# Value strips and divided sums turned by VectorE in 32x32 blocks, with new orders in the slots

### What is the reference?

```python
attn = jax.nn.softmax(jnp.where(allowed, scores, -jnp.inf), axis=-1)   # allowed: j <= i and i - j < 64
ctx = jnp.einsum('bhqk,bhkd->bhqd', attn, v)
ctx = ctx.transpose(0, 2, 1, 3).reshape(b, s, D_OUT)
x = _layernorm(x + jnp.einsum('bso,po->bsp', ctx, w_out) + b_out)
logits = jnp.einsum('bsh,he->bse', x, gate_w) + gate_b
topv, topi = jax.lax.top_k(logits, 2)
x = _layernorm(x + sum_of_two_chosen_experts(x, softmax(topv), topi))
```

### What does the change do?

VectorE turns the bank of strips in 32x32 blocks straight from PSUM (`turn_strips`), takes the reciprocals and divides from SBUF, and turns the divided sums in 32x32 blocks (`turn_heads`). Each block of the divided sums has 16 columns in use and 16 columns of zeros, so they fill two blocks of 128 rows, and the projection is two accumulated matmuls with two weight blocks, `woT`, with rows of zeros. The strip copy and head copy of ScalarE and the five transpositions of TensorE are gone. In the lists, ScalarE makes the key slots right after the keys and copies the rows of maxima right after the second exponentials; TensorE projects ahead of the weighted values and does the ranks last; VectorE turns and divides between the pieces of the routing. Left out here: names of semaphores, the set-up of `wo_rows` and `woT`, which now has two memsets and one more transposition and copy, and the lines of the end that follow the renaming.

```diff
...
         w_rows = sb("w_rows", [P, 4, P])
-        wo_rows = sb("wo_rows", [P, 2, 2, QT // 2])
+        wo_rows = sb("wo_rows", [P, 2, 4, QB])
         wT = sb("wT", [P, 3, P])
-        woT = sb("woT", [P, P])
+        woT = sb("woT", [P, 2, P])
         gate = sb("gate", [P, E])
...
         probs = [[sb(f"probs{i}{a}", [P, HEADS * QT]) for a in range(2)] for i in range(2)]
-        o_strips = sb("o_strips", [P, 4, 2, QT])
-        o_den = sb("o_den", [P, 4, 4])
-        o_norm = sb("o_norm", [P, 4, 4, HD])
-        oT = sb("oT", [P, P])
+        o_turned = sb("o_turned", [P, 4, 2, 2, QB])
+        o_den = sb("o_den", [P, 4, 2, 2])
+        o_norm = sb("o_norm", [P, 4, 2, QB])
+        oT = sb("oT", [P, 2, 2, QT])
         res = sb("res", [P, P])
...
-            def strips(t):
-                wait(eng, o_filled, count(t, 1, 1))
-                wait(eng, strips_T_made, count(t, 1, 0))
-                eng.copy(o_strips[:, :, :, :].rearrange("p b a q -> p a b q"),
-                         o_bank[:, :].rearrange("p (a b q) -> p a b q", a=2, b=4)).then_inc(strips_copied, 1)
-
-            def heads_T(t):
-                wait(eng, oT_made, count(t, 1, 1))
-                wait(eng, y_made, count(t, 1, 0))
-                eng.copy(oT[:, :], norm_bank[:, 0:P]).then_inc(oT_ready, 1)
-
             def x1_T(t):
...
                     exps(t, 0)
-                if has(s, 2, STEPS + 1):
-                    heads_T(later(t, -2))
                 if has(s, 3, STEPS + 2):
...
                     keys(unit_at(t, 2))
-                if has(s, 1, STEPS):
-                    strips(later(t, -1))
+                    if s != -2:
+                        key_slots(unit_at(t, 2))
                 if has(s, 0, STEPS - 1):
                     exps(t, 1)
+                if has(s, -1, STEPS - 2):
+                    rows_of_tops(later(t, 1))
                 if s == -2:
...
                     store_keys(eng, 0).then_inc(k_out, 16)
-                if t[1] % 2 == 0 and has(s, -2, STEPS - 4):
+                if s == -2:
                     key_slots(unit_at(t, 2))
...
-            def strips_of():
-                return norm_bank[:, :].rearrange("p (b j n) -> p b j n", b=4, j=4)
+            def turn_strips(t):
+                wait(eng, o_filled, count(t, 1, 1))
+                wait(eng, o_ready, count(t, 1, 0))
+                eng.transpose(o_turned[:, :, :, :, :].rearrange("p b h q n -> p (b h q n)"),
+                              o_bank[:, :]).then_inc(strips_turned, 1)
             def denominators(t):
-                wait(eng, strips_T_made, count(t, 1, 1))
-                wait(eng, o_ready, count(t, 1, 0))
-                eng.reciprocal(o_den[:, :, :], strips_of()[:, :, :, 2 * HD:2 * HD + 1].rearrange(
-                    "p b j o -> p b (j o)")).then_inc(den_ready, 1)
+                eng.wait_ge(strips_turned, count(t, 1, 1))
+                eng.reciprocal(o_den[:, :, :, :], o_turned[:, :, :, :, 2 * HD:2 * HD + 1].rearrange(
+                    "p b h q o -> p b h (q o)")).then_inc(den_ready, 1)
             def divide(t):
-                wait(eng, oT_made, count(t, 1, 0))
                 eng.wait_ge(den_ready, count(t, 1, 1))
+                wait(eng, oT_ready, count(t, 1, 0))
                 for h in range(2):
-                    ins = eng.tensor_tensor(o_norm[:, h:4:2, :, :],
-                                            strips_of()[:, h:4:2, :, HD * h:HD * h + HD],
-                                            o_den[:, h:4:2, :].unsqueeze(3).to_broadcast([P, 2, 4, HD]), ALU.mult)
+                    ins = eng.tensor_tensor(o_norm[:, :, :, HD * h:HD * h + HD],
+                                            o_turned[:, :, h, :, HD * h:HD * h + HD],
+                                            o_den[:, :, h, :].unsqueeze(3).to_broadcast([P, 4, 2, HD]), ALU.mult)
                 ins.then_inc(o_ready, 1)
+
+            def turn_heads(t):
+                wait_apart(eng, wait_value, const_ready, o_ready, count(t, 1, 1))
+                if is_step(t, 0):
+                    eng.wait_ge(o_zeros, 1)
+                wait(eng, y_made, count(t, 1, 0))
+                eng.transpose(oT[:, :, :, :].rearrange("p b a q -> p a b q"),
+                              o_norm[:, :, :, :].rearrange("p (a b) q n -> p a b (q n)", a=2)).then_inc(oT_ready, 1)
             def residual(t):
...
                     split_queries(unit_at(t, 3))
+                if divides:
+                    turn_strips(out_t)
+                    denominators(out_t)
                 if routes:
                     places_of_experts(route_t)
+                if divides:
+                    divide(out_t)
+                if routes:
                     places_of_chosen(route_t)
+                if divides:
+                    turn_heads(out_t)
                 if routes:
                     sum_places(route_t)
-                if divides:
-                    denominators(out_t)
-                if routes:
                     whole_places(route_t)
-                if divides:
-                    divide(out_t)
                 if s == EARLY + 3:
...
                     wait(eng, v_ready, ucount((t[0], t[1] // 2), 1, 1))
-                    wait(eng, strips_copied, count(t, 1, 0))
+                    wait(eng, strips_turned, count(t, 1, 0))
                 wait(eng, probs_ready, count(t, 4, 2 * a + 2))
...
-            def strips_T(t):
-
-                wait(eng, strips_copied, count(t, 1, 1))
-                wait_apart(eng, wait_value, const_ready, res_chain, count(t, 3, -2))
-                for b in range(4):
-                    ins = eng.transpose(norm_bank[:, P * b:P * b + P],
-                                        o_strips[:, b, :, :].rearrange("p a q -> p (a q)"), ident[:, :])
-                ins.then_inc(strips_T_made, 1)
-
-            def heads_T(t):
-                wait(eng, o_ready, count(t, 1, 1))
-                eng.transpose(norm_bank[:, 0:P], o_norm[:, :, :, :].rearrange("p b j d -> p (b j d)"),
-                              ident[:, :]).then_inc(oT_made, 1)
-
             def project_out(t):
                 wait(eng, oT_ready, count(t, 1, 1))
-                eng.matmul(norm_bank[:, 256:384], oT[:, :], woT[:, :]).then_inc(y_made, 1)
+                wait_apart(eng, wait_value, const_ready, res_chain, count(t, 3, -2))
+                for b in range(2):
+                    ins = eng.matmul(norm_bank[:, 256:384], oT[:, b, :, :], woT[:, b, :], start=(b == 0), stop=(b == 1))
+                ins.then_inc(y_made, 1)
             def early_totals():
...
                 if has(s, 2, STEPS + 1):
-                    heads_T(later(t, -2))
+                    project_out(later(t, -2))
                 if has(s, 3, STEPS + 2):
...
                     weighted_values(out_t, 1)
-                if has(s, 2, STEPS + 1):
-                    project_out(later(t, -2))
                 if has(s, 3, STEPS + 2):
...
                     values(unit_at(t, 0), s == STEPS - 2)
-                if has(s, 3, STEPS + 2):
-                    ranks(later(t, -3))
                 if odd:
...
                     tops_T(later(t, 1))
-                if out_t is not None:
-                    strips_T(out_t)
+                if has(s, 3, STEPS + 2):
+                    ranks(later(t, -3))
...
```

More of the change, by code:

```diff
@@ L316, in moe_layer_program @@
         o_filled = sem("o_filled")
-        strips_copied = sem("strips_copied")
-        strips_T_made = sem("strips_T_made")
+        strips_turned = sem("strips_turned")
         den_ready = sem("den_ready")
         o_ready = sem("o_ready")
-        oT_made = sem("oT_made")
+        o_zeros = sem("o_zeros")
         oT_ready = sem("oT_ready")
@@ L758, in _ @@
             eng.copy(wT[:, 2, :], unit_bank[:, 2 * P:3 * P]).then_inc(weights_ready, 1)
-            eng.copy(woT[:, :], unit_bank[:, 3 * P:4 * P]).then_inc(weights_ready, 1)
+            eng.copy(woT[:, 0, :], unit_bank[:, 3 * P:4 * P]).then_inc(weights_ready, 1)
+            eng.copy(woT[:, 1, :], norm_bank[:, 0:P]).then_inc(weights_ready, 1)
             eng.wait_ge(halo_ready, 1)
@@ L874, in slot @@
                     gap_of_two(later(t, -3))
-                if has(s, -1, STEPS - 2):
-                    rows_of_tops(later(t, 1))
             run_slots(eng, slot)
@@ L881, in piece @@
                 if name == "values":
-                    heads_T((0, STEPS - 1))
                     x1_T((0, STEPS - 2))
@@ L935, in _ @@
                               ALU.add).then_inc(dve_const, 1)
+            eng.memset(wo_rows[:, :, :, 2 * HD:QB], 0.0).then_inc(dve_const, 1)
+            eng.memset(o_norm[:, :, :, 2 * HD:QB], 0.0).then_inc(o_zeros, 1)
             eng.wait_ge(weights_loaded, 32)
[L938 to L942, removed]
+            eng.tensor_copy(wo_rows[:, :, :, 0:2 * HD],
+                            w_rows[:, 3, :].rearrange("p (b j d) -> p b j d", b=2, j=4)).then_inc(dve_const, 1)
```

(10 more changed lines are left out.)

### Where does the old version spend its time?

The page is one execution under the profiler, slowest core; times in us unless marked ns, Lnnn a source line. Parts: engine busy times, 40 slices in busy tenths (PEclk is TensorE's granted clock), DMA queues, the critical chain, the costliest instruction groups (busy, mean ns, idle before and its releaser), DMA issues.

```text
span 337.3 us, 8063 instructions
## 1 busy us (share of the span) xinstructions
PE 259.8 (77%) x1935; PEld 183.1 (54%) x1935; DVE 194.9 (58%) x680; ACT 156.8 (46%) x426; POOL 167.4 (50%) x306
## 2 busy tenths in 40 slices
PE   2468887987879888689957996969999999997000
PEld 1246665665656656566734665546666677665000
DVE  5663445544555545455483777637777777775082
ACT  3536766644765546655532472414444443433033
POOL 6765022553445545446675457434455555555241
PEclk9999999997998979899985899879999999999655
DMA  5552425365483746738643011231111111100332
GB/s 142 159 152 82 146 73 148 97 188 166 129 239 120 201 141 167 216 102 232 204 154 79 11 32 40 73 80 31 46 45 45 42 47 43 44 27 16 129 150 94
DMA packets 33989, 36.52 MB, mean 108 GB/s; under 512 B 4972, under 2 KB 30062, under 8 KB 33824
## 3 DMA queue, kind: packets, MB, share of 16 engines
q1 hardware_dynamic: 30864, 29.69, 30.7%
q0 software_dynamic: 2336, 4.37, 4.0%
q10 hardware_dynamic: 752, 2.03, 1.8%
HBM read 25.48 MB, written 11.05 MB: 108 GB/s over the span
## 4 chain that ended last, share of the span: by engine, by line
PE 57%; DVE 11%; issue 9%; ACT 9%; DMA 5%; POOL 4%; SPq 3%; DVEq 1%; ACTq 0%; POOLq 0%
PE bank L1569 9%; PE bank L1541 8%; PE bank L1532 6%; PE bank L1378 5%; PE bank L1398 4%; PE bank L1348 4%; PE bank L1384 4%; ACT q_quarters L784 3%; PE bank L1564 2%; PE bank L1323 2%; ACT k_slots L800 2%; PE bank L1557 2%; PE bank L1419 2%; PE bank L1356 2%; DMA w_up<-expert_out 2%
## 5 line engine op out<-in xcount | busy, mean ns | idle before, releaser
L718 POOL DMA_INDIRECT expert_out<-probs,tile_x x39 | 38.9, 998 | 51.9 <-DVE probs L1251 46.9
L815 ACT ACTIVATE probs<-bank 128x512 f32<-128x512 f32 x64 | 36.2, 598 | 22.4 <-PE bank L1384 21.5
L1348 PE MATMUL bank<-k_slots,q_quarters 128*128 128x384 f32 x64 | 27.6, 462 | 23.3 <-ACT top_rows L821 12.3
L1256 DVE TENSOR_TENSOR w_rows<-bank,b_up 128x512 f32<-128x512 f32 x39 | 26.9, 690 | 31.5 <-PE bank L1569 31.4
L669 POOL DMA_INDIRECT routed<-rows,place x32 | 33.2, 1038 | 21.8 <-issue 16.6
L1569 PE MATMUL bank<-w_up,x_unit 128*128 x78 | 43.8, 646 | 0.0
L970 DVE TENSOR_REDUCE top<-bank 128x4 f32<-128x384 f32 x64 | 34.5, 549 | 14.5 <-PE bank L1356 11.7
L1541 PE MATMUL bank<-w_gate,x_all 128*128 x156 | 41.7, 391 | 0.5 <-DVE v_aug L1245 0.5
L896 ACT COPY x_unit<-bank 128x128 f32<-128x128 f32 x39 | 10.3, 265 | 58.8 <-PE bank L1549 58.8
L1532 PEld LDWEIGHTS bank<-w_down,xT 128*128 128x128 f32 x156 | 20.7, 191 | 30.8 <-issue 30.8
L1378 PE MATMUL bank<-q_stack,k_stack 128*128 128x256 f32 x128 | 32.3, 335 | 0.4 <-ACT top_rows L821 0.4
(11 more groups left out here) (183 smaller groups left out, 558.0 us busy)
## 6 DMA issues: line engine op xcount, KB each, us to landing
k_stack<-k_scratch SPq DMA_DIRECT2D x28, 160.0 KB
q_stack<-q_scratch SPq DMA_DIRECT2D x62, 64.0 KB
tile_x<-routed SPq DMA_DIRECT2D x39, 65.0 KB, 1.8
k_scratch<-k_parts SPq DMA_DIRECT2D x7, 320.0 KB, 2.3
q_scratch<-q_parts SPq DMA_DIRECT2D x8, 256.0 KB, 2.1
w_up<-in_L_ffn_w_dram SPq DMA_DIRECT2D x16, 128.0 KB, 3.0
w_gate<-in_L_ffn_wg_dram SPq DMA_DIRECT2D x8, 256.0 KB, 3.2
b_up<-in_L_ffn_b_dram SPq DMA_DIRECT2D x2, 1024.0 KB, 6.3
```

The costliest lines, as they stand in the source:

```text
L718: eng.indirect_dma_start(expert_out, bass.IndirectOffsetOnAxis(ap=tile_x[i][:, P:P + 1].bitcast(I32), axis=0), y[i][:, :], None, bounds_ch ...
L815: eng.activation(probs[t[1] % 2][a][:, 512 * h:512 * h + 512], t_bank[h][:, :], ACT.Exp).then_inc(probs_ready, 1)
L1256: eng.tensor_tensor(up[:, :, :].rearrange("p a n -> p (a n)"), up_bank[:, :], of_expert(b_up, e[0]), ALU.add).then_inc(up_ready, 1)
L1348: eng.matmul(scores, q_quarters[i][:, b, :, :], k_slots[i][:, :, QB * b:QB * b + REACH], start=True, stop=False, skip_group_check=True)
```

### How long did it take before?

| | |
|---|---|
| median of 3 runs | 339.09 us (338.79 to 339.99) |
| the profiled execution | 339.05 us, span 337.3 us |
| busy, whole span | TensorE (PE) 259.8 us, VectorE (DVE) 194.9, ScalarE (ACT) 156.8, GpSimd (POOL) 167.4 |
| chain that ended last, by engine | PE 57%, DVE 11%, issue 9%, ACT 9%, DMA 5%, POOL 4% |

### What was expected?

TensorE was taken as nearest to a limit in the attention slots, 144.08 us busy of 175, the rest stalls at slot ends. 339 - 8 (work) - 11 (stalls) = 320 us, range 307 to 332 us.

### What happened to the run time?

New time over old: 0.931, so faster.

The changed kernel takes 315.96 us (313.03 to 317.21, 4 runs) against 338.94 us beside it: ratio 0.931, 95% interval 0.9239 to 0.9381, so 23 us less.

What follows compares the result with a forecast made beforehand.

Steps and rivals of the forecast that it cites:

- The term of the stalls: TensorE's slot-end waits, about 23 us over 16 steps; about half expected back through the new orders, 11 us in the sum.
- The three named waits: TensorE, 60 to 200 us: 8.9 us for picked experts, 7.8 us for row maxima's copy, 2.2 us for key slots.
- The term of the work: TensorE per step: 1.48 us of transpositions removed, 0.71 us of projection added; net 12 us over 16, about 8 reaching the end.
- VectorE's turns: VectorE's 512- and 256-element block transpositions, estimated at about 0.7 and 0.4 us, 1.1 us per step.
- The new stall that was named: Odd slots: the earlier projection waits for turned heads, VectorE first awaiting the query split; no separate size given.
- The expert stage: The stage after the attention slots, claimed to keep its length.
- The route to the other side: VectorE's turns at 2.2 us per step, stalling each slot 1.5 us more than won: 345 us or so; slower 0.08.

### Why was the prediction right in its time and wrong in two of its terms?

The time, 320 us with 307 to 332 us, held: 315.96 us. It was a sum of two terms, 8 us from work taken off TensorE and 11 us from stalls at the slot ends. The stalls gave back about what was forecast; the work gave nothing that the runs can show, and a loss that the sum left out, the clock, gave some microseconds instead. That the sum came out is luck.

**The main cause of the 23 us is the new orders, alone.** Three pieces move: ScalarE makes the key slots (scaled keys that the matmuls of the row maxima read) right behind the keys, it copies the row maxima ahead of the query scalings, and TensorE does the ranks last. With these three moves and nothing else of the change the kernel took 315.6 us, ratio 0.9302 (0.9224 to 0.9379), against 0.931 for the whole; the whole with these three moves undone took 342.54 us, ratio 1.0053. Two of the moves matter one by one: in the changed kernel the maxima's copy put behind the query scalings again cost 8 us (323.94 us; 5 us by the ratios), and the key slots put behind the second exponentials cost 16 us (332.16 us). The second is more than that move alone, since the key slots then stood behind the maxima's copy too, some 5 us of the 16 by an estimate from their waits (2.3 us there, 1.6 us ahead of the copy). The ranks were not moved alone.

**The term of the stalls was about right in idle time, and one loss was missing from it.** It said that of 23 us of stalls half would come back. The 23 us were scaled up from rows of 60 to 200 us, in which one wait for the picked experts, 3.6 us at 177 us, lies behind the slots and stayed. The kernel before in the attention stage, 34 to 174 us (us in total, times, longest):

```profile
PE bank L1348 <- ACT top_rows L821: 11.1, 8, 1.9
PE bank L1446 <- DVE picked L1059: 5.6, 9, 1.4
PE bank L1348 <- ACT k_slots L800: 2.2, 4, 0.8
PE bank L1348 <- issue: 2.1, 2, 1.1
```

The three named waits are 18.9 us there, and all idle time of TensorE happens to be 23.1 us. It was 10.8 us after the change and 9.7 us with the orders alone, so 12 to 13 us came back, where 11 were forecast. What was missing is the clock: after some stalls TensorE worked several microseconds at 1.2 GHz (granted clock 0.51 from 100 to 103 us before, behind 1.7 us of idle time in the 4 us ahead of it). Over the stage this cost 7.0 us before, 3.5 us in the changed kernel and 1.2 us with the orders alone. The key slots were also priced too low, at the 2.2 us of one row: the same matmuls have two more waits of 2.1 us for which the profile names no releaser, and moved back (behind the maxima's copy too) the key slots brought 12.5 us of idle time. One wait row of several that end at the same line is no price for an order.

**The term of the work is the step that failed.** Net 0.78 us per step, 12 us in all, of which 8 us were to reach the end; beside the orders alone none shows. First, it was sized too large. It took the mean duration of one record (0.288 us for a transposition, 0.353 us for a projection's record) as its cost, but records overlap: in the chain of the kernel before, the projection's two records add 0.43 us at full clock, where the sum of their durations is 0.71 us. The stage gives a smaller size: work at full clock fell from 109.9 to 103.7 us, or from 107.1 us with the orders alone, so 3 to 6 us; before and orders alone run the same matmuls, so this measure is good to some 3 us. Second, these were given back. With the old orders 5.8 us less work came with 4.4 us more idle time and 4.4 us more at the lower clock: the waits for the same pieces of ScalarE grew. With the new orders 3.4 us less work came with 1.1 us more idle time and 2.3 us more at the lower clock, in one profiled execution of each; both stages last 118 us. Beside the kernel before alone, the changed kernel seems to bear the term out: 12.3 us less idle time, 3.5 us less at the lower clock and 6.2 us less work make its 22 us. Only the run of the orders alone, which also wins 22 us in this stage, shows that the outcome doesn't rest on the turning.

**What was right.** VectorE's turns, estimated at 0.7 and 0.4 us, take 0.709 and 0.444 us, and VectorE has room for them. The new stall that was named, the projection that waits for turned heads, is there, from 34 to 152 us:

```profile
PE bank L1407 <- DVE oT L996: 4.2, 5, 1.2
```

The expert stage kept its length (163.8 and 162.9 us). The route to the other side, turns at twice the estimate, didn't come about.

**What stays open.** What holds the stage at 118 us, with the turning and without, isn't settled by a run, but the traces point at the loads of stacked queries and keys, once per unit of two slots. Both kernels wait for them at the scores: 4.5 us with the turning, in five of the six units that begin from 53 to 136 us, and 6.7 us without it, in all six from 55 to 137 us. For most of this the profile names no releaser, but these scores too begin 3.6 to 4.2 us behind the end of the last issue of such a load, as those for which it names the load do (3.1 to 4.3 us). SyncE's issues in the changed kernel:

```profile
91.75 0.38 SPq L422 DMA_DIRECT2D k_scratch<-k_parts  x1
92.47 5.08 SPq L413 DMA_DIRECT2D q_stack<-q_scratch  x8
97.59 1.97 SPq L426 DMA_DIRECT2D k_stack<-k_scratch  x4
```

The scores of one unit begin at 86.81 us, the next unit's keys are made by 90.46 us, the store of these keys is issued at 91.75 us, eight loads of queries and four of keys follow until 99.56 us, and the next unit's scores begin at 103.23 us, after 0.44 us of waiting for them: 16.4 us for the round. With the orders alone such a round takes 16.1 us (104.39 to 120.49 us). In this chain the turning even adds something, since its earlier projection stands ahead of the keys: they begin 1.7 to 2.6 us after the unit's first scores (2.5 us at 105.72 us), and 1.3 us after them with the orders alone (at 105.70 us).

No run made this chain shorter. With the projection behind the first half of the weighted values the wait for the turned heads went, but the split of the keys came later and the waits at the scores rose to 7.9 us. Issuing the queries' loads ahead of the keys' store put the store's landing into the chain; it made the changed kernel slower (ratio 0.9497) and left the orders alone no faster (0.9371). So that the loads are the common limit is read from the traces and not shown by a change. Nor do the intervals, some 0.7% to either side, rule out that the turning is worth 2 or 3 us either way.

### What carries over to other kernels?

Where every engine walks a fixed list, look first at what stands ahead of the piece that another engine awaits: moving two pieces of ScalarE (the key slots and the maxima's copy) and one matmul group of TensorE won as much as the whole change that took transpositions and copies away. Work taken off an engine that waits elsewhere can come back as a longer wait, as it did here, so undo the order and the work separately before crediting either. Two kernels that end at the same time may meet a common limit, so look for a chain of transfers that closes on itself from one round to the next. Price a stall with what the clock may do after it, and price a short matmul by what it adds in the chain and not by its duration.

### What did the runs show of the hardware that was not expected?

The stage at the lower clock: the slowest of these kernels, the turning with the old orders, had a granted clock of 0.92 over 143 us, the orders alone 0.99 over 118 us, with nearly the same matmuls. A piece of the chain of the changed kernel behind the stall at 85 us (start, us, what):

```profile
82.53 4.15 DMA k_stack<-k_scratch
86.69 0.12 issue
86.81 0.50 PE bank L1378 x2
...
88.22 0.96 PE bank L1407 x4
...
89.39 1.07 PE bank L1323 x2
```

The projection's four records add 0.96 us here and 0.50 us at 97.13 us, at full clock. TensorE idled 1.9 of the 3 us from 84 us, and the granted clock of the 4 us from 87 us is 0.60.

One load of stacked queries (64 KB) holds the issuing queue 0.63 us (eight in 5.08 us), and the last load of stacked keys landed 4.15 us after its issue; in slots of 8 us, two to a unit, such a chain shows as a wait at the scores (1.4 us at 86.81 us).
